# Edge attention on one core: the order of steps on VectorE, TensorE and ScalarE

**Profiler page.** How to read it: one execution, slowest core, us unless ns; L and a number is a source line. 1 busy time by engine, 2 the same in 40 slices (tenths; PEclk the granted TensorE clock), 3 DMA queues, 4 the chain that set the end, 5 groups by cost and what they waited for, 6 DMA issues and landing times. The chain is left out here.

```text
span 8129.1 us, 101893 instructions
## 1 busy us (share of the span) xinstructions
PE 5543.9 (68%) x26932; PEld 4029.9 (50%) x26932; DVE 4570.9 (56%) x8123; ACT 2383.1 (29%) x6505; POOL 3949.2 (49%) x4040
## 2 busy tenths in 40 slices
PE   3465576666765667677765847978889885677753
PEld 1354344444434444444454735856667574555532
DVE  8386576767764667777758146464464734111146
ACT  2332244444431344444431222221222221111111
POOL 1665555555535555555402655645555551555520
PEclk9677787878777788878887978989989996788765
DMA  2001555556533556656510022323323242212101
GB/s 37 20 1 42 151 168 157 164 159 170 162 93 90 162 159 172 177 163 172 149 46 12 6 78 69 104 75 91 106 70 104 71 112 55 39 36 42 31 3 51
DMA packets 362046, 766.26 MB, mean 94 GB/s; under 512 B 133276, under 2 KB 189493, under 8 KB 360552
## 3 DMA queue, kind: packets, MB, share of 16 engines
q0 software_dynamic: 232848, 605.63, 28.0%
q1 hardware_dynamic: 128707, 154.57, 6.2%
HBM read 717.16 MB, written 42.74 MB: 93 GB/s over the span
## 5 line engine op out<-in xcount | busy, mean ns | idle before, releaser
L1802 POOL DMA_INDIRECT arena<-kv_rows,visit_src x1616 | 1560.7, 966 | 1357.6 <-DVE arena L1867 713.1
L2367 POOL DMA_INDIRECT arena<-piece_rows,visit_src x808 | 798.7, 988 | 677.9 <-PE ps L2429 314.4
L2054 ACT CAST ps<-cat 125x265 bf16 x1616 | 619.5, 383 | 1194.7 <-issue 449.0
L1841 DVE TENSOR_TENSOR stage_ht<-arena,ps 128x1024 f32<-128x1024 f32 x404 | 493.0, 1220 | 683.0 <-DMA key<-arena 357.8
L1955 PE MATMUL ps<-arena,w 125*128 x4848 | 788.8, 317 | 99.2 <-DVE stage_ht L1841 59.3
L924 POOL DMA_INDIRECT sorted<-arena,cat x512 | 547.1, 1068 | 546.6 <-PEq L91 347.2
L1994 PE MATMUL ps<-arena,o 128*125 128x265 f32 x1616 | 634.5, 558 | 255.1 <-DVE ps L1912 208.6
L1994 PE MATMUL ps<-h,cat 128*125 128x265 f32 x1616 | 508.6, 429 | 348.1 <-ACT ps L2054 191.6
L1955 PEld LDWEIGHTS ps<-arena,w 125*128 125x128 bf16 x4848 | 529.8, 111 | 381.5 <-issue 205.4
L2798 POOL DMA_INDIRECT arena<-tab,visit_src x537 | 514.1, 957 | 361.6 <-issue 153.0
L2448 DVE TENSOR_TENSOR arena<-arena,ps 125x256 f32 x808 | 339.9, 421 | 492.0 <-DMA by_low<-w 241.7
(11 more groups left out here) (603 smaller groups left out, 10063.3 us busy)
## 6 DMA issues: line engine op xcount, KB each, us to landing
w<-rel SPq DMA_DIRECT2D x102, 500.0 KB
arena<-kv_rows,visit_src POOLq DMA_INDIRECT x1616
arena<-rel SPq DMA_DIRECT2D x34, 512.0 KB
arena<-piece_rows,visit_src POOLq DMA_INDIRECT x808
kv_rows<-h SPq DMA_DIRECT2D x50, 250.0 KB
arena<-tab,visit_src POOLq DMA_INDIRECT x537
sorted<-arena,cat POOLq DMA_INDIRECT x512
w<-in_L_mix_W SPq DMA_DIRECT2D x8, 1024.0 KB
```

The source lines that it names most:

```text
L1802: nc.gpsimd.indirect_dma_start(ring[k % RG][:, j, :], None, d.kv, bass.IndirectOffsetOnAxis(g.srcv[:, v:v + 1], 0)).then_inc(got[k % RG], 16)
L1841: V.tensor_tensor(pr.rearrange("p (j c) -> p j c", j=GG), ring[k % RG][:, :, 0:D], psQ.rearrange("p (j c) -> p j c", j=GG), ALU.mult).then ...
L2054: nc.scalar.copy(flat[0:P, bass.ds(clean[j], WIDE)], zeros[:, 0:WIDE]).then_inc(s["zeroed"], 1)
L2367: nc.gpsimd.indirect_dma_start(self.rows[v % (self.RG * GG)], None, self.d.pieces, bass.IndirectOffsetOnAxis(g.srcv[:, v:v + 1], 0)).then_ ...
```

**Starting point.**

- Time, median of 3 runs: 7370.03 us (7361.13 to 7373.48)
- Profiled execution, its span: 8129.1 us
- VectorE busy in it: 4570.9 us (56%)
- TensorE busy: 5543.9 us (68%)
- ScalarE busy: 2383.1 us (29%)
- GpSimd busy: 3949.2 us (49%)
- Mean granted clock of TensorE: 0.816
- The two stretches of edge attention: 864.4 to 2363 us and 2640 to 4091 us

**Reference program.**

```python
def _ga_layer(h, src, dst, Wq, Wk, Wv, Wo, g, b):
    n = h.shape[0]
    q = (h @ Wq).reshape(n, H, DK)
    k = (h @ Wk).reshape(n, H, DK)
    v = (h @ Wv).reshape(n, H, DV)
    e = jnp.sum(q[dst] * k[src], axis=-1) / np.sqrt(DK).astype(np.float32)
    m = jax.ops.segment_max(e, dst, num_segments=n)
    a = jnp.exp(e - m[dst])
    z = jax.ops.segment_sum(a, dst, num_segments=n)
    alpha = a / (z[dst] + 1e-09)
    msg = v[src] * alpha[:, :, None]
    agg = jax.ops.segment_sum(msg, dst, num_segments=n).reshape(n, H * DV)
    out = agg @ Wo
    return _layer_norm(out + h, g, b)
```

**Patch.** The same instructions stand in another order on three engines. On VectorE, multiply no longer has rescale behind it; in each turn weigh comes right behind multiply (in n0 behind local_ends), hot is computed one group ahead and stands behind weigh, reduce comes behind hot, rescale is in n1 behind weigh, and one_hot is at the end of n2. On TensorE, turn comes behind add_up in n0; cross, select, factor_row and turn_back are all in n1, cross ahead of add_up and the others behind it. On ScalarE, evict comes first in a turn, with the chain's steps behind it, and the loads of the places for the next evict stand at the end of the turn. The zeroing of banks stays on ScalarE.

```diff
--- before.py
+++ after.py
@@ -1833,15 +1833,13 @@
                 dve.wait_ge(rel[b % 4], 16 * (b // 4 + 1))
                 V.tensor_scalar(ohT[b % 4], ohT[b % 4], g.lane[0:P, :], None, ALU.is_equal).then_inc(s["one_hot"], 1)
 
-            def multiply(k, between=None):
+            def multiply(k):
                 dve.wait_ge(got[k % RG], 16 * GG * (k // RG + 1))
                 if k:
                     dve.wait_ge(s["reduced"], k)
                 dve.wait_ge(s["picked"], k + 1)
                 V.tensor_tensor(pr.rearrange("p (j c) -> p j c", j=GG), ring[k % RG][:, :, 0:D],
                                 psQ.rearrange("p (j c) -> p j c", j=GG), ALU.mult).then_inc(s["multiplied"], 1)
-                if between is not None:
-                    rescale(between)
 
             def reduce(k):
                 b, at = k // SG, (k % SG) * GG * HEADS
@@ -1915,24 +1913,27 @@
             one_hot(1)
             for k in range(GROUPS + LAG - 1):
                 b, n = k // SG, k % SG
-                ripe = b - 1 if n == 2 and 1 <= b <= NB else None
+                chained = 1 <= b <= NB
                 if k < GROUPS:
-                    multiply(k, ripe)
-                elif ripe is not None:
-                    rescale(ripe)
-                if n == 0 and 1 <= b <= NB:
+                    multiply(k)
+                if n == 0 and chained:
                     local_ends(b - 1)
+                if k == LAG - 1:
+                    hot(0)
+                if k >= LAG - 1:
+                    weigh(k - LAG + 1)
+                if n == 1 and chained:
+                    rescale(b - 1)
+                if n == 0 and chained:
+                    carry(b - 1)
+                if LAG - 1 <= k < GROUPS + LAG - 2:
+                    hot(k - LAG + 2)
                 if k < GROUPS:
                     reduce(k)
-                if n == 0 and 1 <= b <= NB:
-                    carry(b - 1)
-                if n == 1 and b >= 1 and b + 1 < NB:
+                if n == 0 and chained:
+                    shift(b - 1)
+                if n == 2 and b >= 1 and b + 1 < NB:
                     one_hot(b + 1)
-                if k >= LAG - 1:
-                    hot(k - LAG + 1)
-                    weigh(k - LAG + 1)
-                if n == 0 and 1 <= b <= NB:
-                    shift(b - 1)
 
         @block.tensor
         def _(pe):
@@ -1996,20 +1997,19 @@
 
             for k in range(GROUPS + LAG):
                 b, n = k // SG, k % SG
-                chained = 1 <= b <= NB
+                chained, crossing = n == 0 and 1 <= b <= NB, n == 1 and 1 <= b <= NB
                 if k < GROUPS:
                     pick(k)
-                if n == 0 and chained:
+                if crossing:
+                    cross(b - 1)
+                if k >= LAG:
+                    add_up(k - LAG)
+                if chained:
                     turn(b - 1)
-                if n == 0 and chained:
-                    cross(b - 1)
-                if n == 1 and chained:
+                if crossing:
+                    select(b - 1)
                     factor_row(b - 1)
                     turn_back(b - 1)
-                if k >= LAG:
-                    add_up(k - LAG)
-                if n == 0 and chained:
-                    select(b - 1)
 
         @block.scalar
         def _(act):
@@ -2037,7 +2037,7 @@
                     act.wait_ge(s["z_kept"], SG * (b - 1))
                 nc.scalar.activation(weight_z[b % 2], psA, ACT.Exp, scale=SCALE).then_inc(s["weights_z"], 1)
 
-            def evict(k):
+            def places(k):
                 _, bank = nc.values_load_multi_w_load_instructions(
                     g.act_steer[:, k * 2 * GG:k * 2 * GG + GG], engines=[nc.scalar.engine], min_val=0, max_val=(SLOTS - 1) * 512,
                     skip_runtime_bounds_check_because="a bank number masked to SLOTS, times 512")
@@ -2047,6 +2047,9 @@
                 _, clean = nc.values_load_multi_w_load_instructions(
                     g.pe_steer[:, k * 2 * GG + GG:(k + 1) * 2 * GG], engines=[nc.scalar.engine], min_val=0, max_val=(SLOTS - 1) * 512,
                     skip_runtime_bounds_check_because="a bank number masked to SLOTS, times 512")
+                return bank, home, clean
+
+            def evict(k, bank, home, clean):
                 for j in range(GG):
                     v = k * GG + j
                     act.wait_ge(s["evicted"], v + 2)
@@ -2062,18 +2065,20 @@
                 a = weight_z[b % 2][:, at:at + GG * HEADS].rearrange("p (j h) -> p j h", j=GG)
                 nc.scalar.copy(heads(ms[k % 2])[:, :, :, DK], a).then_inc(s["z_kept"], 1)
 
+            where = places(0)
             for k in range(GROUPS + LAG):
                 b, n = k // SG, k % SG
-                chained = 1 <= b <= NB
-                if n == 0 and chained:
-                    keep_x(b - 1)
-                if n == 1 and chained:
+                if k >= LAG:
+                    evict(k - LAG, *where)
+                if n == 1 and 1 <= b <= NB:
                     weights(b - 1)
                     factors(b - 1)
-                if k >= LAG:
-                    evict(k - LAG)
                 if LAG - 1 <= k < GROUPS + LAG - 1:
                     keep_z(k - LAG + 1)
+                if n == 0 and 1 <= b <= NB:
+                    keep_x(b - 1)
+                if LAG <= k < GROUPS + LAG - 1:
+                    where = places(k - LAG + 1)
             act.wait_ge(s["evicted"], LIVE + 2)
             act.wait_ge(s["summed"], LIVE + 1)
             nc.scalar.copy(g.sums_all[:, NT * WIDE:(NT + 1) * WIDE], g.ps[0:P, (NT - 1) % SLOTS, 0:WIDE]).then_inc(s["last"], 1)
```

**Outcome.** New time over old: 0.9766, so faster.

The changed kernel takes 7195.88 us (median, 7190.09 to 7197.22) beside 7365.58 us for the kernel before: a ratio of 0.9766, 95% interval 0.9749 to 0.9784, or 170 us less. Forecast were 7170 us and 200 us less.

The account below looks back on a forecast made before the run. No engine was full, so waits between VectorE, TensorE and ScalarE were taken as the bound. Explained waits of 324 us go, 202 + 10 come (112 gained), plus 90 held: about 200, so 7370 becomes 7170 us; range 6980 to 7420.

Parts of the forecast that it names:

- The likeliest case: Whole kernel: about 200 us saved, 7370 becomes 7170 us; own range 6980 to 7290, chance 0.60.
- The walk: Step-by-step timing of one undisturbed batch of four groups, n0 to n3: 24.3 us before, 23.5 us after.
- The scan's 202 us: VectorE's first scan, behind the n0 multiply, newly waits for scores from ScalarE: 2.0 us a batch, 202 us.
- weigh's 10: In n1, weigh on VectorE waits for ScalarE's later exponentials: 0.1 us a batch, 10 us in all.
- The held part: VectorE's unexplained wait ahead of multiply, put down to a DMA: 357.8 us, of which a quarter, 90, was to go.
- the 112 forecast: Gain from explained waits alone: 324 us ahead of multiply go, 202 + 10 us of new waits come.
- the 1.32 us at n3: VectorE's wait ahead of the n3 multiply, as TensorE's add_up needs rescale; moving rescale removes it.
- the 1.41 us at n2: VectorE's wait ahead of the n2 multiply, as ScalarE clears banks late; ScalarE's new order removes it.
- the 1.02 us: ScalarE's idle time before it clears a bank, read as register loading; early loads were to remove it.
- Shift: VectorE's step after the scan, waiting for TensorE's select: 0 to 0.3 us, taken as 0.
- The slow seam: Rival, chance 0.16: TensorE at 1.2 GHz around n0, first scan waits 4.9 us; 170 us slower, 7540 us.
- It does not do what it says: Rival, chance 0.07: another wait replaces those removed, batch for batch; 7370 us, give or take 20.

Follow-up runs that it names:

- second execution: Kernel before, unchanged, profiled again: span 7349.4 us, where the first profiled execution took 8129.1 us.
- e7_rescale_loads: Kernel before with rescale moved behind weigh of n1 and ScalarE's register loads moved to the end of a turn: 7046.1 us, ratio 0.956.
- e1_rescale: Kernel before with rescale alone moved from behind the n2 multiply to the end of n1: 7141.4 us, ratio 0.970.
- e4_rescale_back: Changed kernel with rescale alone put back behind the n2 multiply: 7483.7 us, ratio 1.015 to the kernel before.
- e8_chain_short: Changed kernel with weigh and hot of n0 between multiply and first scan, carry ahead of reduce, select ahead of add_up of n1: 7094.3 us, ratio 0.964.

**Why the prediction was right, and where it was not.**

*The likeliest case, and its own range (6980 to 7290), held.* The walk through the batch is what came. Set at 0 at the n0 multiply, keep_z was to start at 2.51 us, keep_x to end at 3.03 and the scan to start at 3.1; in the batch above they are at 2.57, 2.96 and 2.99. (The 0.1 us that the walk gave the semaphore came from no row; the scan starts 0.03 us behind keep_x's end.) The scan's 202 us are 184.6, weigh's 10 are 7.0, and TensorE's wait for rescale, 210.6 us before, is 9.0. The turns of n1 to n3 were to have no wait ahead of multiply, and but for the first batch of a layer have next to none.

*The held part was mis-sized.* A quarter of 357.8 us, 90 us, was taken, and 0 was there. The Trainium skill (Perfetto Trace Analysis, section "Per-instruction lifecycle: what the profiler-reported window actually captures") says that a matmul's end in a profile is an estimate. I had weighed whether the held time was TensorE's own work; it was neither work nor a lasting wait, for a second execution has none of it. The hint was in the sum's own frame: the profile was 759 us longer than the median, and I built on a wait that no row explained.

*What stood in its place was the clock.* I walked a batch at 2.4 GHz and took it for the mean. The split that follows compares batches by the level they saw; it was not forced by an edit. In the second execution 20 of 100 batches before hold that level throughout, and take 24.12 us; the mean is 25.24, so the lower level cost 1.12 us a batch. After, the walk at 2.4 GHz is 9.60 + 4.65 + 4.65 + 4.16 = 23.06 us and the mean 23.64 (n2 is 4.65 us long at 2.4 GHz and 4.67 where it sees the lower level: VectorE is the later engine there. n1 sees the lower level in all 100 batches; its mean stands in the sum, since VectorE waits only 8.2 us in the 100 turns). The walk gives (24.12 - 23.06) x 101 = 107 us, beside the 112 forecast; the clock gives (1.12 - 0.58) x 101 = 55 us. Their sum, 162 us, is near the 170 measured. The lower level itself did not become rarer, 6.2 us a batch beside 5.8; 3.3 of it now lie in n1, where VectorE hardly waits for TensorE. The forecast of 200 was 112 of the right kind and 90 of a wrong one. That it came within 30 us of the 170 is in part luck: the clock's 55, which no term had, stand where the 90 were put.

*Rescale and ScalarE: the pair was right, the split was not.* I gave rescale the 1.32 us at n3 (133 us) and ScalarE the 1.41 us at n2 (142 us), 275 together. Alone they bring 225 and 46, together 253. Rescale's term left out the clock behind the stop: the n3 multiply waits 1.40 us where n2 held 2.4 GHz, and 2.69 where it did not. ScalarE's term left out that rescale, where it stands unmoved, makes TensorE wait all the longer, so that n2 holds 2.4 GHz less often; and weigh then waits for the exponentials. The row of the 1.02 us in the earlier trace rows names add_up as what ended it; that the loads filled that time was a reading, and the 95 us that e7_rescale_loads gains on e1_rescale bear it out.

*Shift* was put at no wait; it has 69.4 us, but had 58.6 before, so the change adds 11. Of the 98 batches with a chain, 43 held 2.4 GHz in n0; there shift waits 0.00 us, as in the walk, and in the other 55 it waits 1.16.

*The rivals.* The slow seam did not come. In 57 of 100 batches the turn of n0 sees the lower level, but nearly always behind the scan: in 96 of the 98 batches with a chain the 3 us ahead of the n0 multiply and the 3 us behind it are at 2.4 GHz. The scan waits 1.73 us in the turns that see it and 1.77 in the others, and in none over 2.1, where this rival had 4.9 (the 4.8 us in the row above stand at the end of a layer, where no multiply is left). What the lower level costs in n0 is shift's wait, and such a turn is 10.58 us in place of 9.60. The Trainium skill (TensorE: Matmul & The Clock Gate, section "A second HAM failure mode: psum-queue depth-cycling") says that short pauses between groups of matmuls can be enough to make the clock swing. The trace agrees, in the changed kernel (all 100 turns of n1 see the lower level) as in e4_rescale_back and e8_chain_short; the stops that cost most were before the change, at rescale. "It does not do what it says" is out: no wait took the place of multiply's in n1 to n3.

The change brings 170 us, where rescale and the early loads alone bring 320 (e7_rescale_loads). Its order of rescale is worth 288 us in it; its order at the seam costs 105 to 137.

**What to carry to other kernels.**

A wait of TensorE is priced as the wait and the slower work behind it: look at the duration of the next matmuls, not only at the idle time in the bracket, and at whether another engine waits for their end; in n1 of the changed kernel VectorE hardly does, and the lower level costs next to nothing there. When a step is moved behind other work, put work of the waiting engine between its input and its use; here that was worth 137 us. A profile whose span is 10% over the timed median is taken again before a wait in it gets a term in a sum.

**What the runs showed of the hardware.**

I had not expected that more work on TensorE could make a kernel faster: eight matmuls of 128x128 in a stop of 2.67 us (1.24 us of work, 1.02 us of the stop left) had the granted clock back at 1.00 behind it in place of 0.50, and took 125 us off the whole. Nor had I expected that stops as short as 0.67 and 1.32 us in a row (e8_chain_short, for cross and select) would be followed by an add_up of 3.46 us in place of 2.10.
